# Macaron block, attention with queries and keys as two float16 parts: scores and maxima on separate row halves of the array

**Trace summary.** How to read it: one execution, slowest core, us unless ns; L and a number is a source line. 1 busy time by engine, 2 the same in 40 slices (tenths; PEclk the granted TensorE clock), 3 DMA queues, 4 the chain that set the end, 5 groups by cost and what they waited for, 6 DMA issues and landing times. The chain is left out here.

```text
span 4045.6 us, 109188 instructions
## 1 busy us (share of the span) xinstructions
PE 3972.0 (98%) x46221; PEld 2256.5 (56%) x46221; DVE 3656.0 (90%) x6441; ACT 2606.5 (64%) x3177; POOL 601.1 (15%) x767
## 2 busy tenths in 40 slices
PE   5999999999999999999999999999999999999999
PEld 4777765555654446874444444444444444677776
DVE  8998864699999999999999999999999997699887
ACT  3444445477777777777777777777777778344443
POOL 2334433200000000000000000000000000143433
PEclk9999999999999999999999999999999999999999
DMA  3000004301010010001101001011100100100000
GB/s 144 1 1 1 1 9 142 124 21 28 23 32 29 21 41 21 25 28 30 30 21 40 22 23 39 21 30 32 28 23 22 40 21 14 42 13 20 16 16 21
DMA packets 77936, 126.97 MB, mean 31 GB/s; under 512 B 27720, under 2 KB 56840, under 8 KB 75528
## 3 DMA queue, kind: packets, MB, share of 16 engines
q1 hardware_dynamic: 77448, 119.99, 10.2%
HBM read 73.20 MB, written 36.96 MB: 27 GB/s over the span
## 5 line engine op out<-in xcount | busy, mean ns | idle before, releaser
L1315 DVE TENSOR_REDUCE stats<-ps_b 128x1 f32<-128x512 f32 x4016 | 2488.1, 682 | 99.5 <-PE ps_b L1364 2.0
L1302 ACT ACTIVATE probs<-ps_s 128x1024 f32<-128x1024 f32 x2048 | 1983.8, 1021 | 649.1 <-PE ps_s L1398 649.1
L1364 PE MATMUL ps_b<-w_ffn 96*32 96x512 bf16 x10688 | 1095.4, 381 | 3.2 <-PEq L980 2.9
L1376 PE MATMUL ps_o<-probs,w_qkvT 128*32 128x512 f32 x8192 | 1080.8, 592 | 0.6 <-ACT probs L1302 0.6
L1398 PE MATMUL ps_s<-w_ffn 99*32 99x512 bf16 x10752 | 971.1, 380 | 0.5 <-ACT probs L1302 0.5
L848 PE MATMUL ps_gu_f<-w_ffn,zT_f 128*128 128x352 f32 x2048 | 630.0, 461 | 1.3 <-DVE x_res L1511 0.9
L1398 PEld LDWEIGHTS ps_s<-w_ffn 99*32 99x32 bf16 x10752 | 350.0, 98 | 382.9 <-issue 201.5
L1364 PE MATMUL ps_b<-K,Q 96*32 96x512 bf16 x5376 | 554.8, 380 | 0.2
L1364 PEld LDWEIGHTS ps_b<-w_ffn 96*32 96x32 bf16 x10688 | 339.7, 96 | 383.7 <-issue 183.4
L1398 PE MATMUL ps_s<-Q,K 99*32 99x512 bf16 x5632 | 504.5, 380 | 2.1 <-ACT probs L1302 2.1
L848 PEld LDWEIGHTS ps_gu_f<-w_ffn,zT_f 128*128 128x128 f32 x2048 | 380.5, 191 | 192.1 <-issue 2.7
(11 more groups left out here) (167 smaller groups left out, 3002.5 us busy)
## 6 DMA issues: line engine op xcount, KB each, us to landing
w_ffn<-qk_parts_dram SPq DMA_DIRECT2D x84, 192.0 KB
w_ffn<-qk_parts_dram SPq DMA_DIRECT2D x84, 128.0 KB
qk_parts_dram<-factor SPq DMA_DIRECT2D x32, 256.0 KB, 2.8
qk_parts_dram<-w_ffn SPq DMA_DIRECT2D x32, 256.0 KB, 3.2
qk_parts_dram<-first_group SPq DMA_DIRECT2D x32, 256.0 KB, 2.5
factor<-denom_dram SPq DMA_DIRECT2D x64, 128.0 KB, 4.9
out<-x_res SPq DMA_DIRECT2D x16, 512.0 KB, 2.6
v_then_heads<-y SPq DMA_DIRECT2D x224, 32.0 KB
```

The costliest lines, as they stand in the source:

```text
L1302: nc.scalar.activation(probs[:, (2 * kt + half) % 4, :], ps_s[:, half, :], ACT.Exp, scale=float(DH) ** -0.5).then_inc(exped, 1)
L1315: nc.vector.tensor_reduce(mx[:, s, k // 4, bass.ds(k % 4, 1)], ps_b[:, bank, :], AX.X, ALU.max).then_inc(bank_free, 1)
L1364: last = nc.tensor.matmul(ps_b[j:j + STRIP, bank, :], Q[s][0:PAIRS, qt * P + j:qt * P + j + STRIP], K[s][0:PAIRS, kb * 512:(kb + 1) * 512] ...
L1376: last = nc.tensor.matmul(ps_o[32 * c:32 * c + 32, :], V[s][:, kt, :], probs[:, (2 * kt + c // 2) % 4, (c % 2) * 512:(c % 2 + 1) * 512], s ...
```

**Timings so far.**

| | before |
|---|---|
| median of 3 runs | 4049.93 us (4049.44 to 4050.71) |
| span of the profiled execution | 4045.6 us |
| mean granted TensorE clock | 0.998 |
| TensorE matmul busy, whole span | 3972.0 us (98%) |
| VectorE busy, whole span | 3656.0 us (90%) |
| ScalarE busy, whole span | 2606.5 us (64%) |
| GpSimd busy, whole span | 601.1 us (15%) |
| 1500 to 2500 us (attention): TensorE, VectorE, ScalarE busy | 999.75, 958.40, 753.78 us |

**Computes.**

```python
def _L0_attn_ref(x, w_qkv, w_out):
    qkv = jnp.einsum('bte,fe->btf', x, w_qkv)
    qkv = qkv.reshape(b, t, 3, NUM_HEADS, DIM_HEAD)
    q, k, v = (qkv[:, :, 0], qkv[:, :, 1], qkv[:, :, 2])
    scores = jnp.einsum('bihd,bjhd->bhij', q, k) * scale
    weights = jax.nn.softmax(scores, axis=-1)
    attn = jnp.einsum('bhij,bjhd->bhid', weights, v)
    concat = attn.transpose(0, 2, 1, 3).reshape(b, t, NUM_HEADS * DIM_HEAD)
    return jnp.einsum('btf,ef->bte', concat, w_out)
...
x = x + 0.5 * _L0_ffn_ref(_layernorm(x, axis=-1), L0_ffn_w_gate, L0_ffn_w_up, L0_ffn_w_down)
x = x + _L0_attn_ref(_layernorm(x, axis=-1), L0_attn_w_qkv, L0_attn_w_out)
x = x + 0.5 * _L0_ffn_ref(_layernorm(x, axis=-1), L0_ffn_w_gate, L0_ffn_w_up, L0_ffn_w_down)
```

**Change tried.**

- Queries and keys are two float16 parts instead of three bfloat16 parts. Three products of parts give the scores, so a maxima matmul has 48 rows and a score matmul 51, with the three rows of the maximum first.
- Each head's copy of the queries and keys is held twice: on partitions 64 to 111 for the maxima and on partitions 0 to 50 for the scores. There are two slots instead of three; eight DMAs load a head instead of six.
- The projection weights of each head are multiplied by powers of two that are computed from the weights' largest elements during the first FFN (a load, a store and a broadcast load, and a chain of VectorE operations). The exponential takes the inverse scale per head, and the negated maximum is scaled on GpSimd, which makes five steps of four.
- In the projection stage the second part is one subtraction on VectorE, in two halves per chunk; the third part's copy on ScalarE and subtraction on GpSimd are gone.
- The order of the groups, the strips of 32 columns, the ring of three banks and the values matmuls are as they were.

```diff
-PAIRS = 6 * DH
-ROWS = PAIRS + 3
-LOADS = 6
+PARTS = 2
+PAIRS = 3 * DH
+NEG = 3
+ROWS = NEG + PAIRS
+MAX_ROW = 64
+LOADS = 4
+GROWTH = 8.0
+ONES = 2.0**13
+SMALLEST = 2.0**-50
 GROUP = P // DH
 OUT_MOVES = 8
-def load_head(sp, m, Q, K, n, loaded, lo=0, hi=LOADS):
-    k = 0
-    for s, dst, order in ((0, Q, ((0, 3, True), (1, 2, True), (2, 1, True))),
-                          (1, K, ((0, 3, False), (0, 2, False), (0, 1, False)))):
-        row = 0
-        src = m.qk_parts[s].rearrange("a (g d) t -> a g d t", d=DH)
-        for part, times, same in order:
-            if same:
-                ap = src[part:part + 1, n].broadcast_to([times, DH, S])
-            else:
-                ap = src[part:part + times, n]
-            if lo <= k < hi:
-                sp.dma_start(dst[row:row + times * DH, :], ap).then_inc(loaded, 16)
-            row += times * DH
-            k += 1
+def load_head(sp, m, Q, K, n, row, loaded, lo=0, hi=LOADS):
+    q, k = (m.qk_parts[s].rearrange("a (g d) t -> a g d t", d=DH) for s in range(2))
+    moves = ((Q, 0, 2, q[0:1, n].broadcast_to([2, DH, S])), (K, 0, 2, k[0:2, n]), (Q, 2, 1, q[1:2, n]), (K, 2, 1, k[0:1, n]))
+    for to, at, times, ap in moves[lo:hi]:
+        sp.dma_start(to[row + at * DH:row + (at + times) * DH, :], ap).then_inc(loaded, 16)
 class Memory:
...
     LO, HI = 0, 3 * KT
-    def __init__(self, nc, m, norm):
...
+    def __init__(self, nc, m, norm, ctx, w_qkv, amax_home):
         self.nc, self.m, self.norm = nc, m, norm
+        self.w_qkv, self.amax_home = w_qkv, amax_home
+        self.raw_loaded, self.amax_ready, self.amax_stored, self.amax_spread, self.scale_step = (
+            ctx.enter_context(nc.semaphore(n)) for n in ("qk_raw_loaded", "qk_amax_ready", "qk_amax_stored", "qk_amax_spread", "qk_scale_step"))
+        home = m.va[:, 4 * S:5 * S]
+        self.raw = home[:, 0:4 * D].rearrange("p (r d) -> p r d", d=D)
+        self.spread = home[:, 4 * D:6 * D]
+        small = home[:, 6 * D:]
+        self.amax = small[:, 0:4]
+        self.largest, self.power, self.factor = (small[:, 2 * H * k + 4:2 * H * (k + 1) + 4] for k in range(3))
+    def sync(self, sp):
+        sp.dma_start(self.raw, self.w_qkv[0:2 * D, :].rearrange("(r p) d -> p r d", p=P)).then_inc(self.raw_loaded, 16)
+        sp.wait_ge(self.amax_ready, 1)
+        sp.dma_start(self.amax_home.rearrange("o (p r) -> (o p) r", p=P), self.amax).then_inc(self.amax_stored, 16)
...
+        sp.dma_start(self.spread, self.amax_home.broadcast_to([P, 2 * D])).then_inc(self.amax_spread, 16)
+    def scales(self, dve, k):
...
+            nc.vector.tensor_scalar(self.largest, self.largest, SMALLEST, None, ALU.max).then_inc(self.scale_step, 1)
+        if k == 2:
+            nc.vector.tensor_scalar(self.power.bitcast(I32), self.largest.bitcast(I32), EXPONENT, None, ALU.bitwise_and).then_inc(self.scale_step, 1)
+        if k == 3:
+            nc.vector.reciprocal(self.factor, self.power).then_inc(self.scale_step, 1)
+        if k == 4:
+            nc.vector.tensor_scalar(self.factor, self.factor, GROWTH * (1.0 + 2.0**-12), None, ALU.mult).then_inc(self.scale_step, 1)
+        if k == 5:
+            nc.vector.tensor_scalar(self.factor.bitcast(I32), self.factor.bitcast(I32), EXPONENT, None, ALU.bitwise_and).then_inc(self.scale_step, 1)
+        if k == 6:
+            nc.vector.scalar_tensor_tensor(out=m.exp_scale[:], in0=self.power[:, 0:H], scalar=float(DH) ** -0.5 / GROWTH**2,
+                                           in1=self.power[:, H:], op0=ALU.mult, op1=ALU.mult).then_inc(self.scale_step, 1)
+        if k > 6:
+            c, a = (k - 7) // 2, (k - 7) % 2
+            part = blocks_of(m.w_qkvT[:, c, a * D:(a + 1) * D])
+            nc.vector.tensor_tensor(part, part, spread(self.factor[:, a * H:(a + 1) * H], D), ALU.mult).then_inc(m.qk_scaled, 1)
     def vector(self, dve, i):
+        if i == self.AMAX_AT:
+            dve.wait_ge(self.raw_loaded, 16)
+            self.nc.vector.tensor_reduce(self.amax, self.raw, AX.X, ALU.max, apply_absolute_value=True).then_inc(self.amax_ready, 1)
+        if self.SCALES_AT <= i < self.SCALES_AT + 7 + 2 * KD:
+            self.scales(dve, i - self.SCALES_AT)
         if i == NT:
             dve.wait_ge(self.norm.stats_in, self.HI)
             self.norm.variance(dve, 0, self.LO, self.HI)
...
-NEG_STEPS, NEG_LOADS = 4, 3
-PARTS = 3
+NEG_STEPS, NEG_LOADS = 5, NEG
 LEAD = 16
 def head_slots(m):
-    slots = m.w_ffn[0:ROWS, :].bitcast(BF16)
-    Q = [m.Q0[:]] + [slots[:, 2 * s * S:(2 * s + 1) * S] for s in range(2)]
-    K = [m.K0[:]] + [slots[:, (2 * s + 1) * S:(2 * s + 2) * S] for s in range(2)]
+    slots = m.w_ffn[:, 0:2 * S].bitcast(F16)
+    Q = [slots[:, 2 * s * S:(2 * s + 1) * S] for s in range(2)]
+    K = [slots[:, (2 * s + 1) * S:(2 * s + 2) * S] for s in range(2)]
     return Q, K
...
         pool.wait_ge(m.neg_step, n * NEG_STEPS + k)
     pool.wait_ge(m.neg_ready, n + 1)
-    link(nc.gpsimd.tensor_tensor(m.neg_parts[:, 0], m.neg, m.zeros, ALU.add), 1)
-    link(nc.gpsimd.tensor_tensor(m.neg_rest, m.neg, m.neg_parts[:, 0], ALU.subtract), 2)
-    link(nc.gpsimd.tensor_tensor(m.neg_parts[:, 1], m.neg_rest, m.zeros, ALU.add), 3)
+    link(nc.gpsimd.tensor_tensor(m.neg_scaled, m.neg, m.shrink, ALU.mult), 1)
+    link(nc.gpsimd.tensor_tensor(m.neg_parts[:, 0], m.neg_scaled, m.zeros, ALU.add), 2)
+    link(nc.gpsimd.tensor_tensor(m.neg_rest, m.neg_scaled, m.neg_parts[:, 0], ALU.subtract), 3)
+    link(nc.gpsimd.tensor_tensor(m.neg_parts[:, 1], m.neg_rest, m.zeros, ALU.add), 4)
     nc.gpsimd.tensor_tensor(m.neg_parts[:, 2], m.neg_rest, m.neg_parts[:, 1], ALU.subtract).then_inc(m.neg_step, 1)
 def load_neg_rows(sp, m, Q):
-    for k in range(3):
-        sp.dma_start(Q[PAIRS + k:PAIRS + k + 1, :].rearrange("o (t q) -> o t q", q=P),
+    for k in range(NEG):
+        sp.dma_start(Q[k:k + 1, :].rearrange("o (t q) -> o t q", q=P),
                      m.neg_T[k * KT:(k + 1) * KT, :]).then_inc(m.neg_loaded, 16)
...
-                        dve.wait_ge(middle, END)
-                        nc.vector.tensor_tensor(parts[1 - q][2], rest[:], parts[1 - q][1], ALU.subtract).then_inc(low, 1)
-                    for n, (lo, hi) in enumerate(halves(i)):
-                        dve.wait_ge(high, i + n + 1)
-                        if i >= 1:
-                            dve.wait_ge(low, i + n)
-                        nc.vector.tensor_tensor(rest[:, lo:hi], ps_qk[:, lo:hi], parts[q][0][:, lo:hi], ALU.subtract).then_inc(rested, 1)
-                        if i == END:
-                            if n == 0:
-                                dve.wait_ge(neg_turned, 1)
-                                nc.vector.tensor_copy(m.neg_T, ps_T[0:3 * KT, 0].bitcast(BF16)[:, 0:P]).then_inc(neg_kept, 1)
-                            dve.wait_ge(middle, i + n + 1)
-                            nc.vector.tensor_tensor(parts[q][2][:, lo:hi], rest[:, lo:hi], parts[q][1][:, lo:hi], ALU.subtract).then_inc(low, 1)
+                    for n, (lo, hi) in enumerate(HALVES):
+                        dve.wait_ge(high, 2 * i + n + 1)
+                        nc.vector.tensor_tensor(parts[q][1][:, lo:hi], ps_qk[:, lo:hi], parts[q][0][:, lo:hi], ALU.subtract).then_inc(low, 1)
+                        if i == END and n == 0:
...
                     for b in range(4):
                         for k, count in ((0, 2), (2, 1)):
-                            to = Q[s][PAIRS + k:PAIRS + k + count, :].rearrange("k (t b r) -> k b t r", b=4, r=32)
+                            to = Q[s][k:k + count, :].rearrange("k (t b r) -> k b t r", b=4, r=32)
                             sp.dma_start(to[:, b], m.neg_turned[32 * b:32 * b + count * KT, 16 * k:16 * k + 32]).then_inc(neg_loaded, 16)
                 def body(g, s):
-                    if not isinstance(g, int) or g + 2 < NH:
-                        if known(g, 1):
-                            sp.wait_ge(scored, g * 2 * KT)
-                            load_head(sp, m, Q[(s + 2) % SLOTS], K[(s + 2) % SLOTS], g + 2, qk_loaded[(s + 2) % SLOTS])
+                    if known(g, 1):
+                        sp.wait_ge(scored, g * 2 * KT)
+                        if g + 2 < NH:
+                            load_head(sp, m, Q[g % 2], K[g % 2], g + 2, MAX_ROW, max_loaded[g % 2])
+                        if g + 1 < NH:
+                            load_head(sp, m, Q[(g + 1) % 2], K[(g + 1) % 2], g + 1, NEG, score_loaded[(g + 1) % 2])
                     if g == 1:
                         sp.wait_ge(m.parts_stored[1], 16 * 2 * PARTS * NT // CHUNK // 2)
                     if known(g, 1):
...
                 store_parts(sp, m, 1, chunks - 1, m.last_parts)
-                load_head(sp, m, Q[2], K[2], 2, qk_loaded[2])
+                load_head(sp, m, Q[1], K[1], 1, NEG, score_loaded[1])
+                sp.wait_ge(neg_ready, 1)
+                load_head(sp, m, Q[0], K[0], 2, MAX_ROW, max_loaded[0])
                 heads(sp, body, lambda: None)
...
```

(72 more changed lines are left out.)

79 lines of the change are left out of this document (39 added, 40 removed).

**Forecast.** TensorE bounds attention and VectorE would bind next: a tile falls from 2.61 to 2.51 us, 1004 x 0.10 = 100 us less, with projection and scale computation cancelling. Sum: 4050 - 100 = 3950 us, range 3895 to 4030.

**Effect.** The edit saved 1.1% of the run time.

| | before | changed kernel |
|---|---|---|
| median of 4 runs | 4050.32 us | 4004.06 us (4002.66 to 4006.49) |
| span of the profiled execution | 4045.6 us | 4001.7 us |
| mean granted TensorE clock | 0.998 | 0.996 |
| TensorE matmul busy, whole span | 3972.0 us | 3777.3 us |
| VectorE busy, whole span | 3656.0 us | 3660.8 us |

The ratio is 0.9888 (95% interval 0.9874 to 0.9902): 46 us faster, where 100 us were forecast. The span is 43.9 us shorter. Attention has 42.6 us of it (2659.4 against 2616.8 us between the starts of the first and last exponential), the stretch before it 1.4 us, and the second FFN nothing (591.0 and 591.1 us from the last exponential's start to the end).

What follows compares the result with a forecast made beforehand.

Steps and rivals of the forecast that it cites:

- TensorE bound attention before: In attention TensorE is the limit before the change; a key tile took 2.61 us.
- VectorE would bind next at 2.41 us a tile: In attention VectorE becomes the limit: maxima reductions of 0.60 us each, 2.41 us per key tile.
- the row halves overlap: In attention a maxima group runs beside a score group; TensorE then needs about 1.74 us per tile, plus two switches.
- two switches between 64-row and 128-row matmuls: On TensorE in each key tile, estimated at 0.16 us a switch, making 2.1 us of TensorE time in all.
- GpSimd's fifth step: At each head's transpose in attention, a fifth GpSimd step adds about 0.3 us to VectorE's wait.
- allowance for bank waits around the values matmuls and at head starts: In attention, 0.05 us added to VectorE's 2.46 us per tile, giving 2.51 us.
- the 0.7 us of work per head: On VectorE per attention head: reduce and transpose, about 0.4 us, plus about 0.3 us of wait for GpSimd.
- the scale computation in the first FFN: In the first FFN, it takes up the few us that projection with two parts instead of three gives back.
- The strongest rival: In attention row groups do not overlap and both switches are paid: 330 us more, 4380 us; chance of slower 0.14.

**Why the direction was right and the size was wrong.**

The main cause of the 46 us gain: matmuls on rows 0 to 50 and on rows 64 to 111 run side by side. In the changed kernel a maxima group (four matmuls whose results VectorE reduces out of a ring of three PSUM banks) and a score group (four matmuls whose results ScalarE exponentiates) start 0.01 us apart, where they used to take turns at 0.22 us. A key tile (four groups of either kind and one values group, the float32 matmuls behind them) held TensorE for 2.61 us and now comes every 2.52 us. Fewer rows alone do not give this: the kernel before with its attention matmuls cut to 66 rows, the two kinds still in turns, took 4034.8 us, 15 us less.

The main cause of the gain staying at half of the 100 us forecast: VectorE, the next limit, is kept waiting in every tile by the undivided values group, behind which the next maxima stand in TensorE's order while VectorE uses up what the ring's three banks hold. With each values group issued as two halves, the same kernel took 3909.8 us, 94 us less. That the number of banks is the other half of this cause follows from the order of the starts; no run had a fourth bank.

Point by point:

- That TensorE bound attention before and that VectorE would bind next at 2.41 us a tile: read rightly. VectorE's reductions came every 0.60 us, 2.40 us a tile, once the values groups were halved.
- That the row halves overlap, and that two switches between 64-row and 128-row matmuls cost 0.33 us a tile together: they overlap, and the switches cost about 0.10 and 0.14 us. TensorE had slack, as forecast.
- That GpSimd's fifth step adds about 0.3 us of VectorE's time per head: the right mechanism, a little small. VectorE waited 0.42 us; with its transpose one reduction later the kernel took 3972.0 us, 32 us less.
- **The step that failed** is the size of the allowance for bank waits around the values matmuls and at head starts, 0.05 us a tile. It was put in as a round figure and not worked out as a loop. The loop runs from the last maxima group of a tile, which waited for a bank, to the values group (0.32 us), through it (1.00 us), to the start of the next maxima group's reduction (0.45 us), through that (0.69 us) and back to the bank: 2.52 us with the hand-over. So VectorE loses 0.11 us in each tile, not 0.05. With the per-head work a tile averages 2.56 us (40.99 us a head, the mean of 62 heads, over 16 tiles) and not 2.51: 1004 x 0.05 = 50 us of the 54 us that the forecast missed by.
- Rounding in the forecast's sum hid part of the miss. Four reductions of 0.601 us are 2.40, not 2.41 us, and the 0.7 us of work per head over 16 tiles makes 2.45, not 2.46. Unrounded, the same terms give 2.498 us against 2.611, 113 us less or 3937 us, so the allowance was further off than the 3950 us suggest.
- The loop could have been estimated from the kernel before: a slot of 0.22 us, the values group 0.86, a maxima group 0.41, a reduction 0.68 and the forecast's own 0.33 for two switches make 2.50 us, without the hand-overs between engines. That is already more than VectorE's 2.40. Without the switches it is 2.17 us, well below the 2.61 us for which TensorE was busy, so the loop could not be seen there.
- The remaining 4 us lie at the ends of attention. The last head, which has no maxima beside it, took 43.1 us against 39.6 (from the last reduction of negated maxima to the last exponential). The exponential's per-head scale column, which the forecast left out, makes one exponential 1110 ns instead of 1021; with a constant scale that stretch took 41.6 us, so the column accounts for 1.5 us of the 3.5. Where the other 2.0 us went was not tested. The first head took 32.3 against 30.5 us (from the first exponential to the first reduction of negated maxima), with the granted clock at 0.50 from 797 to 803 us, where it was 1.00 in the kernel before. The stretch before attention gave 1.4 us back. The forecast let the scale computation in the first FFN eat that gain up, but the end of that FFN did not move (ScalarE's last activation there of 128x704 starts at 569.94 us against 569.95).
- The longer exponential does not set the tile: with a constant scale the kernel took 4002.0 us.
- The strongest rival, no overlap plus switches at 4380 us, did not come. A kernel that looks like it is far slower still: with the score and maxima matmuls of the kernel before cut to rows 0 to 50 and 0 to 47, all on one half, they did take turns, but the granted clock fell to 0.50 as well, and the time was 6875.3 us. What two halves without overlap would cost at full clock, no run shows.

The halved values groups gain nothing by themselves: in the kernel before they took 4064.8 against 4049.9 us. They pay only where TensorE has slack that a ring keeps out of reach. With the halved groups and the later transpose together the kernel took 3882.1 us, 3.1% less than the changed kernel (4005.7 us beside it) and 4.2% less than the one before. Nothing tried here lowers VectorE's 0.60 us per reduction.

**What to carry to other kernels.**

When an engine is relieved, the next bound isn't only the next busiest engine. Follow one buffer of the ring round: the wait for it, everything in order behind that wait, and the reader that frees it. If that is longer than the reader's work for one round, break the longest block on it in two. And look at side chains that feed a wait of the engine that becomes the limit: here one more step of GpSimd cost about 32 us until the wait was moved.

**What the runs showed of the hardware that was not expected.**

- The granted clock depended on whether TensorE's attention matmuls used both row halves. With maxima and score matmuls at 64 rows, all on the lower half, it was 1.00 (2.4 GHz) in the projections (545 to 795 us, TensorE busy for 235.1 us of them) and 0.50 (1.2 GHz) from there on through attention, and the kernel took 6874.2 us in its one run. With 66 rows it was 1.00 in attention and 4034.8 us. From 1500 to 2500 us TensorE was busy for 1000.0 and 999.7 us. With 48 and 51 rows on the two halves side by side it was 1.00 too. Why it falls, no run shows.
- A column of per-partition scales in place of a constant made a 128 x 1024 exponential 1110 ns instead of 1021 ns.
- A reduction of 128 x 512 lasts 0.68 us in the trace but the next starts 0.60 us after it, so gaps of up to 0.08 us beyond that spacing show as no idle time. VectorE's idle time before its reductions was 10.8 us per 1000, while the gaps of 0.11 us per tile make 391 x 0.11 = 43 us.
